# Local attention keys: one copy out of PSUM and transfers within SBUF, with keys ahead of queries

**Profile.** How to read it: one execution, slowest core, us unless ns; L and a number is a source line. 1 busy time by engine, 2 the same in 40 slices (tenths; PEclk the granted TensorE clock), 3 DMA queues, 4 the chain that set the end, 5 groups by cost and what they waited for, 6 DMA issues and landing times.

```text
span 3932.8 us, 94590 instructions
## 1 busy us (share of the span) xinstructions
PE 3525.5 (90%) x23736; PEld 2935.7 (75%) x23736; DVE 2578.9 (66%) x9370; ACT 2737.2 (70%) x6685; POOL 1801.7 (46%) x2086
## 2 busy tenths in 40 slices
PE   7999999999999699999889998998999898999994
PEld 5787877878778587777777777777777777777773
DVE  4555555656556577777777777777777777777773
ACT  5565655756556587777778777777777777777772
POOL 0000000000000376676667666676667666766671
PEclk9999999999999799999999999999999999999997
DMA  2010000100000100000000000000000000000000
GB/s 102 27 40 30 34 34 27 40 28 38 30 31 36 49 3 2 3 10 24 7 4 7 26 8 4 7 26 7 4 3 12 23 4 3 8 26 7 4 4 14
DMA packets 62423, 78.53 MB, mean 20 GB/s; under 512 B 30135, under 2 KB 42037, under 8 KB 60981
## 3 DMA queue, kind: packets, MB, share of 16 engines
q1 hardware_dynamic: 62004, 74.13, 5.5%
HBM read 24.85 MB, written 1.05 MB: 7 GB/s over the span
## 4 chain that ended last, share of the span: by engine, by line
PE 64%; DVE 11%; issue 11%; ACT 9%; POOL 3%; ACTq 1%; DMA 1%; DVEq 0%; SPq 0%; POOLq 0%; PEldq 0%; PEld 0%
PE bank L1273 8%; PE bank L1257 7%; PE bank L1343 7%; PE bank L1326 6%; PE bank L410 6%; PE bank L1187 4%; PE bank L1264 4%; PE bank L1189 4%; PE bank L1188 4%; PE bank L1334 4%; PE bank L1318 3%; PE bank L402 3%; DVE turns L1067 3%; ACT qk_raw L857 2%; DVE ssum L1072 2%
## 5 line engine op out<-in xcount | busy, mean ns | idle before, releaser
L465 ACT ACTIVATE p_e<-s_m,row_min 128x128 f32<-128x128 f32 (+2 forms) x2560 | 953.2, 424 | 40.9 <-issue 19.9
L426 DVE CUSTOM_DVE_ANT_0 s_m<-bank,mask_l,q_neg 128x128 f32<-128x128 f32 (+1 forms) x1536 | 500.3, 363 | 343.1 <-PE bank L1326 329.5
L474 ACT ACTIVATE p_t<-bank 128x256 f32<-128x256 f32 (+2 forms) x1024 | 464.1, 453 | 316.9 <-PE bank L1264 252.8
L694 POOL TENSOR_TENSOR rinv<-sfl,neg_half 128x8 f32<-128x8 f32 x384 | 684.3, 1782 | 0.0
L426 DVE CUSTOM_DVE_ANT_0 s_m<-bank,mask_w,sink_g 128x128 f32<-128x128 f32 (+1 forms) x1024 | 388.2, 415 | 441.5 <-PE bank L1257 437.6
L1343 PE MATMUL bank<-v_both,p_t 128*128 128x65 f32 x4608 | 616.3, 270 | 68.1 <-DVE o_n L451 68.0
L1343 PEld LDWEIGHTS bank<-v_both,p_t 128*128 128x128 f32 x4608 | 581.6, 193 | 91.1 <-issue 87.6
L495 POOL TENSOR_TENSOR row_sink<-row_min,rows_b 128x4 f32<-128x4 f32 x256 | 51.0, 199 | 1161.3 <-DVE row_min L426 1161.3
L1326 PE MATMUL bank<-f_arena 128*128 128x256 f32 (+1 forms) x1536 | 513.9, 417 | 43.4 <-ACT f_arena L878 32.3
L692 POOL TENSOR_TENSOR r_s<-turns 128x512 f32<-128x512 f32 x384 | 528.2, 1376 | 30.7
L1063 DVE TENSOR_TENSOR turns<-qk_raw,cos_s 128x512 f32<-128x512 f32 x384 | 302.3, 787 | 272.5 <-ACT qk_raw L857 270.9
(11 more groups left out here) (148 smaller groups left out, 7137.6 us busy)
## 6 DMA issues: line engine op xcount, KB each, us to landing
w_stage<-wr_arena SPq DMA_DIRECT2D x40, 384.0 KB, 2.6
raw<-in_wqkv SPq DMA_DIRECT2D x7, 1536.0 KB, 6.0
w_stage<-wr_arena SPq DMA_DIRECT2D x40, 256.0 KB, 2.3
w_stage<-wg_arena SPq DMA_DIRECT2D x24, 384.0 KB, 2.6
w_stage<-wg_arena SPq DMA_DIRECT2D x24, 256.0 KB, 2.3
wo_l<-in_wo_l SPq DMA_DIRECT2D x12, 256.0 KB, 2.8
f_in<-x_cur SPq DMA_DIRECT2D x24, 128.0 KB
f_in<-x_cur SPq DMA_DIRECT2D x24, 127.0 KB
```

Source lines behind the costliest of these rows:

```text
L426: nc.vector.tensor_tensor_reduce(out=s_m[:, t, e * w:(e + 1) * w], in0=bank[B_S[t]][:, e * w:(e + 1) * w], in1=mask, scale=scale(t, head), ...
L465: last = nc.scalar.activation(p_e[:, t, o:o + w], s_m[:, t, e * w:(e + 1) * w], ACT.Exp, bias=row_min[:, c:c + 1], scale=-1.0)
L474: nc.scalar.activation(p_t[:, t, 0:2 * (pad + w)].rearrange("p (e n) -> p e n", e=2)[:, :, 0:w], bank[B_T[t]][:, 0:2 * (pad + w)].rearrang ...
L694: nc.gpsimd.tensor_tensor(rinv[:, buf, :], sfl[:, buf, :], neg_half[:, 0:HC], ALU.pow).then_inc(lp_inv.sem, 1)
```

**Old kernel.**

- time, median of 3 runs (lowest, highest): 3943.82 us (3936.27, 3948.56)
- profiled execution, its own time: 3934.61 us
- its span in the profile: 3932.8 us
- TensorE (PE) busy: 3525.5 us, 90%
- weight loads (PEld) busy: 2935.7 us, 75%
- ScalarE (ACT) busy: 2737.2 us, 70%
- VectorE (DVE) busy: 2578.9 us, 66%
- GpSimd (POOL) busy: 1801.7 us, 46%
- chain that ended last: PE 64%, DVE 11%, issue 11%, ACT 9%, POOL 3%, DMA 1%

**Task.**

```python
def attn_layer(x, Wqkv, qs, ksc, Wo):
    q, k, v = jnp.split(x @ Wqkv, 3, -1)             # 16 heads x 64
    q, k, v = (sh(q), sh(k), sh(v))                  # b h n d
    q = l2norm(q) * qs
    k = l2norm(k) * ksc
    q = q * cos * scale + rotate_half(q) * sin * scale
    inv = 1.0 / scale
    k = k * cos * inv + rotate_half(k) * sin * inv
    out = local_attention(q, k, v)                   # window 32, softmax(8 * q k)
    return out.transpose(0, 2, 1, 3).reshape(b, n, INNER) @ Wo

for i in range(DEPTH):                               # DEPTH = 6
    x = attn_layer(shift_tokens(x), ...) + x
    x = ffn_layer(shift_tokens(x), ...) + x
```

**Change tried.** Queries and keys change places: the new `kind_of` makes chunks 0 and 1 of a half its keys and 2 and 3 its queries. A turned key chunk is copied out of its bank in one instruction of 128 partitions into `k_flat`, a free part of `raw`, and two transfers on SyncE's queue (64 partitions, 128 KB each) place it in the two planes. TensorE's scores wait for these transfers too, and the next copy into `k_flat` waits for the transfers of the chunk before. On SyncE's queue the loads of weights are put among the placements in another order.

```diff
@@ -146,6 +146,7 @@
         qt_l = f_arena[:, 0:LP * S].rearrange("p (q s) -> p q s", s=S)
         kt_l = f_arena[:, LP * S:3 * LP * S].rearrange("p (q e s) -> p q e s", e=2, s=S)
 
+        k_flat = raw[:, QKV:QKV + 1024].rearrange("p (c n) -> p c n", c=2)
         f_in = sb("f_in", [P, FT, DM])
         f_xb = sb("f_xb", [P, FT, DM])
         f_xn = sb("f_xn", [P, FT, DM])
@@ -235,6 +236,7 @@
         lp_out = sig("lp_out", 4)
         lt_ps = sig("lt_ps", 4, 2)
         lt_act = sig("lt_act", 4, 1)
+        k_moved = [sig(f"k_moved_{c}", 32, 32) for c in range(2)]
         l_res = sig("l_res", 1, 1)
 
         f_ld = sig("f_ld", 16 * 3)
@@ -266,9 +268,13 @@
             eng.wait_ge(phase_end.sem, k * 5)
             settle(eng)
 
+        def kind_of(n):
+
+            return n // 2 if n >= 4 else 1 - n // 2
+
         def chunk_columns(z, n):
 
-            kind, t = n // 2, n % 2
+            kind, t = kind_of(n), n % 2
             return slice(kind * INNER + z * 512, kind * INNER + (z + 1) * 512), t
 
 
@@ -565,27 +571,58 @@
                 settle(sp)
                 load_qkv(l + 1)
 
+            def place_keys(z, c, it):
+
+                hs = it * 2 + z
+                sp.wait_ge(lt_act.sem, lt_act.after(hs, c + 1))
+                settle(sp)
+                sp.wait_ge(B.scores.sem, B.scores.after(it, 0 if z else -HC))
+                settle(sp)
+                for e in range(2):
+                    r = slice(HD * e, HD * e + HD)
+                    sp.dma_start(kt_l[r, 4 * z:4 * z + 4, e, c * P:c * P + P],
+                                 k_flat[r, c, :].rearrange("p (q n) -> p q n", n=P)).then_inc(k_moved[c].sem, 16)
+
+            def reload_wo(l, half, it):
+                sp.wait_ge(B.y.sem, B.y.after(it, (half + 1) * LP // 2))
+                settle(sp)
+                load_wo(l, half)
+
             def double(l, c, place):
                 it = batch_number(l, c, 0)
                 fi, slot = chunk_of(l, c, place)
+                place_keys(1, 1, it)
+                if place == "start":
+                    reload_wo(l, 1, it - 1)
                 if place != "first":
                     load_shifted(slot, fi, l_res.after(it, 0))
                 if place == "end":
                     sp.wait_ge(lw1_lo.sem, lw1_lo.after(l, 1))
                     settle(sp)
                     load_w1(l + 1)
-                    for half in range(2):
-                        sp.wait_ge(B.y.sem, B.y.after(it + 1, (half + 1) * LP // 2))
-                        settle(sp)
-                        load_wo(l + 1, half)
+                if place in ("first", "start"):
+                    reload_qkv(l)
+                place_keys(0, 0, it + 1)
+                place_keys(0, 1, it + 1)
+                place_keys(1, 0, it + 1)
+                place_keys(1, 1, it + 1)
+                if place == "last":
+                    return
+                place_keys(0, 0, it + 2)
+                place_keys(0, 1, it + 2)
+                if place == "end":
+                    reload_wo(l + 1, 0, it + 1)
+                place_keys(1, 0, it + 2)
                 if place == "start":
-                    reload_qkv(l)
                     sp.wait_ge(f_res.sem, f_res.after(fi, 2))
                     settle(sp)
                     load_w2(l)
-                if place == "first":
-                    reload_qkv(l)
-
+
+            for moved in k_moved:
+                sp.sem_inc(moved.sem, moved.prime)
+            sp.wait_ge(zeros.sem, 2)
+            for z, c in ((0, 0), (0, 1), (1, 0)):
+                place_keys(z, c, 0)
             all_layers(sp, double)
             load_shifted(FC - 1, L * FC - 1, l_res.after(L * NB - 1, 1))
             end_phase(sp, 2)
@@ -683,7 +720,7 @@
 
             def norm_chunk(z, c, it):
                 hs = it * 2 + z
-                t, kind, buf = c % 2, c // 2, c % 2
+                t, kind, buf = c % 2, kind_of(c), c % 2
                 pool.wait_ge(lp_sum.sem, lp_sum.after(hs, c + 1))
                 pool.wait_ge(lt_ps.sem, lt_ps.after(hs, c - 1))
                 settle(pool)
@@ -695,7 +732,7 @@
                 pool.wait_ge(lp_inv.sem, lp_inv.after(hs, c + 1))
                 settle(pool)
                 if kind == 0:
-                    if c == 0:
+                    if c == 2:
 
                         pool.wait_ge(B.masked.sem, B.masked.after(it, 0 if z else -LH))
                         settle(pool)
@@ -867,16 +904,14 @@
             def keep_chunk(z, c, it):
                 hs = it * 2 + z
                 act.wait_ge(lt_ps.sem, lt_ps.after(hs, c + 1))
-                act.wait_ge(B.scores.sem, B.scores.after(it, 0 if z else -HC))
                 ts = slice(c % 2 * P, c % 2 * P + P)
                 turned = bank[B_R][:, :].rearrange("p (q c) -> p q c", c=P)
-                if c < 2:
-                    last = nc.scalar.activation(qt_l[:, 4 * z:4 * z + 4, ts], turned, ACT.Copy)
+                if kind_of(c) == 0:
+                    act.wait_ge(B.scores.sem, B.scores.after(it, 0 if z else -HC))
+                    nc.scalar.activation(qt_l[:, 4 * z:4 * z + 4, ts], turned, ACT.Copy).then_inc(lt_act.sem, 1)
                 else:
-                    for e in range(2):
-                        r = slice(HD * e, HD * e + HD)
-                        last = nc.scalar.activation(kt_l[r, 4 * z:4 * z + 4, e, ts], turned[r], ACT.Copy)
-                last.then_inc(lt_act.sem, 1)
+                    act.wait_ge(k_moved[c].sem, k_moved[c].after(hs, 0))
+                    nc.scalar.activation(k_flat[:, c, :], bank[B_R][:, :], ACT.Copy).then_inc(lt_act.sem, 1)
 
             def affine(fi, b):
                 act.wait_ge(f_t3.sem, f_t3.after(fi, 1))
@@ -1057,7 +1092,7 @@
                 if n not in QK:
                     return
                 hs, c, t = it * 2 + z, n, n % 2
-                kind, ps = c // 2, qk_raw[:, t, :]
+                kind, ps = kind_of(c), qk_raw[:, t, :]
                 dve.wait_ge(lp_act.sem, lp_act.after(hs, n + 1))
                 dve.wait_ge(lp_rot.sem, lp_rot.after(hs, c - 1))
                 nc.vector.tensor_tensor(
@@ -1313,7 +1348,7 @@
                 pe.wait_ge(lp_out.sem, lp_out.after(hs, c + 1))
                 pe.wait_ge(lt_act.sem, lt_act.after(hs, c))
                 pe.wait_ge(B.o_sb.sem, last_pair)
-                src = r_s if c < 2 else r_n
+                src = r_s if kind_of(c) == 0 else r_n
                 for k in range(4):
                     last = nc.tensor.transpose(bank[B_R][:, k * P:(k + 1) * P],
                                                src[:, c % 2, k * P:(k + 1) * P], ident[:, :])
@@ -1379,6 +1414,8 @@
 
                             hs = it * 2 + {-2: 0, 6: 1, 14: 2}[i]
                             pe.wait_ge(lt_act.sem, lt_act.after(hs, 4))
+                            for moved in k_moved:
+                                pe.wait_ge(moved.sem, moved.after(hs, 32))
                             pe.wait_ge(lp_act.sem, lp_act.after(hs, 6))
 
                     def taken(s):
```

**Estimate beforehand.** The prediction took TensorE, busy nine tenths of the local stage, as the bound, so ScalarE copies count only where TensorE waits. Gains of 22 + 12 + 13 = 47 us gave 3,897 us, range 3,855 to 3,942 us.

**After the run.** The kernel now needs 1.3% more time.

The changed kernel takes 3994.12 us (median of 4 runs, 3992.23 to 3999.86) against 3943.02 us: 1.0133 times the time before, 95% interval 1.0114 to 1.0152. It is 51 us slower. The profiled execution took 3992.86 us, with a span of 3991.0 us.

What follows compares the result with a forecast made beforehand.

Steps and rivals of the forecast that it cites:

- 12 us of gain from the swap: Local stage, TensorE's 21 waits (19.7 us) for GpSimd's late key multiplication: query chunks need only a 334 ns scaling; 12 us gained.
- The two terms for ScalarE: Local stage, key copies halved: 22 us from the last chunk's copy, 13 us from other relieved ScalarE time reaching the chain.
- the wait for the last chunk's copy: End of each half: TensorE waited 38 times, 32.3 us, behind two key copies; one copy instead gains 38 x 0.59 = 22 us.
- 13 us, a seventh of 90: Local stage: of the other 90 us of relieved ScalarE time, a seventh reaches the chain, 13 us.
- The rival: Key transfers queue or land late; TensorE waits about 0.5 us more per half-batch's keys, about 3,965 us; chance of slower 0.11.

**Why the prediction was wrong.**

The prediction was 3,897 us, 47 us faster; the kernel became 51 us slower.

**The main cause is the order, not the copies or the transfers.** Keys ahead of queries puts GpSimd's multiplication of a key chunk by its inverse norms (1.05 us by itself) onto VectorE's rotations (the products of the rotary embedding) of the query chunks that come next. A rotation that starts while it runs is held until it ends. Before, the keys were the last chunks of a half that VectorE rotates, so little followed to be held: 5 rotations started under the multiplication, and 146 after the change, with 98 us of excess. VectorE's rotations grew from 593 ns (256 columns) and 789 ns (512) in the mean to 670 and 885 ns with unchanged medians. The order alone, with the old copies and no transfers, took 4057.53 us against 3944.36. Without the multiplication in either kernel the whole change gained 40 us (3951.57 to 3911.84), where with it in both it lost 50.

**The step that failed: pricing the new order only by TensorE's direct waits, and VectorE's side of it at nothing.** The prediction counted 12 us of gain from the swap, because TensorE had waited 19.7 us at the turns (its transposes of the chunks) for the multiplication of late keys, and a query chunk needs only a short scaling there. It did not ask what else runs at the time to which the multiplication moves. The order cost 113 us by itself. Even the 12 us did not come. Of the 19.7 us, 10.1 were four waits of the first batch, before 1360 us, where little else runs; from there to 3840 us TensorE, its weight loads included, waited 9.6 us for the multiplication and 1.6 us for the scaling. After the change it was 4.1 and 6.9 us (1360 to 3900 us): 11.2 us became 11.0.

**How 98 us of VectorE reach the end.** VectorE writes the attention output `o_n` and the feed-forward's result `x_cur` behind the rotations in its order. TensorE's wait for `o_n` grew from 68.0 to 119.1 us, in 84 waits both times, and that for `x_cur` from 22.3 to 35.2 us, in 22 waits both times. A wait for `x_cur` is 1.01 us or, after the change, mostly 1.87 us: longer by one held rotation (0.42 to 1.27 us). Without the multiplication in the changed kernel these 22 waits took 22.2 us. TensorE also ran longer at half its clock (1.2 instead of 2.4 GHz), 164 us of the local stage against 61; 89 of the 164 us began within 1.5 us after a wait of 1.85 us or more for `o_n` or `x_cur`, which no stretch did before. Its unchanged 23736 matmuls took 33 us longer. Of the 58 us by which the profiled span grew, 33 are this slower matmul work and 25 are idle time of TensorE: the 64 us by which these two waits grew, less 31 us of waits for ScalarE that went, and smaller ones. With the multiplication in four pieces TensorE waited 33.2 us for `o_n`, ran at half clock for 72 us and was busy for 3522.1 us, and the time was 3917.14 us.

**The hold in the trace and on a page.** A rotation reads two inputs from SBUF. One of 256 columns took 0.42 us free and about 1.27 us when it started under the key multiplication, while VectorE's sum `ssum`, with one SBUF input, stayed at 675 ns in the mean when it started under GpSimd's large instructions. Rotations that started under GpSimd's power `rinv` (128x8, 1.8 us) stayed at 0.42 us. The Trainium skill's page "SBUF — State Buffer", section "SBUF: two separate sides", says that the port pair that VectorE and GpSimd share is an exclusive lock: a VectorE instruction with two SBUF inputs and a GpSimd instruction that reads SBUF exclude each other, and whichever starts first has the pair for its whole instruction. The trace agrees for the large instructions. It does not agree for `rinv`, which also reads SBUF, and the measurement decides. That the ports are the cause was not tested by a run of its own.

**What was right.** The two terms for ScalarE. ScalarE's busy time fell by 103 us. With queries last, the wait for the last chunk's copy fell from 32.3 to 16.9 us, 15 us where the prediction had 22. For the rest of the saved copying it counted 13 us, a seventh of 90, a share that it gave no row for; TensorE's waits for the turned attention output `o_t`, which ScalarE copies too, fell by 16.0 us, to none. That the size came so near is luck: with keys first in both kernels, one copy and transfers against two copies gained 63 us (4057.53 to 3994.12), of which 44.0 us are waits for `o_t`, held up by the two copies at their early place. The keys lay in time, as forecast: the transfers landed in 2.4 us and no wait of TensorE for them is to be found. **The rival** that the prediction named for a slower kernel, late transfers, gave a time on the right side (3,965 us) by a mechanism that did not occur; by its own 0.5 us for each of the 96 half-batches it would have been 48 us more than before, 3,992 us, and that nearness to the measured time would have been luck too.

**What stays open.** The 113 us of the order are not the multiplication alone: the two pairs of runs with and without it put about 90 us on it (50 us of loss against 40 us of gain), and in the kernel with the order alone the waits for `o_t` are 28 us longer than before, behind the two key copies. No run separates the two. GpSimd's other large instructions moved too: 23 rotations started under `wv_lo`, a difference for the feed-forward, before and after, with 10 and 25 us of excess. Why the stretches at half clock that come with the waits for `qk_raw`, which did not grow, went from 51 to 75 us is not shown. Neither the transfers with queries first nor the new order of the weight loads on SyncE's queue was run by itself.

**What to carry to other kernels.**

Before reordering work on one engine, look at which instructions of another engine it will then run beside, and whether the two have been seen to hold each other: one line's minimum, median and maximum show it (408/418/1525 ns here, in the trace before the change). A large GpSimd instruction beside VectorE work with two SBUF inputs is then a candidate to be moved to where VectorE does something else, or to be cut into pieces: here four pieces cost GpSimd 103 us and gave the kernel 77. A change can be a gain in one part and a larger loss in another; running one part by itself found 63 us of gain inside 51 us of loss. And a wait that is read as a total should be looked at by place: half of the 19.7 us that were to be won at the turns lay in the first batch.

**What the hardware showed that was not expected.**

- The hold goes by the data that the GpSimd instruction moves, as far as these kernels show, not by its length: 128x512 sums, products and differences of about 1.0 to 1.7 us and 128x128 products of 0.40 us held rotations to their end, the 128x8 power of 1.8 us and the 128x8 scalings did not. Size and kind of operation are not told apart by this, as no rotation started under a power of another size, and the profile's spans on GpSimd are rough.
- Cutting GpSimd's multiplication in four raised its cost from 227.9 to 330.6 us over 190 chunks and still paid.
- Taking GpSimd work away from the kernel before (the multiplication, 215 us) made it 7 us slower, not faster: what remains moves and meets other rotations.
